# Recurrent attention block: z gates computed ahead and held in SBUF, one fused triangular solve on VectorE, and mixing by 32x32 blocks

**Trace summary.** One profiled execution on the slowest core, in us unless ns is written; L12 is line 12 of the kernel. 1 busy time (PEld: TensorE's weight loads), 2 busy tenths in 40 slices (PEclk: granted clock), 3 DMA queues, 4 the chain that ended last, 5 costly groups with the idle time before them and its releaser, 6 DMA issues.

```text
span 421.2 us, 6458 instructions; the slowest of 8 cores (411.2 to 421.2 us)
## 1 busy us (share of the span) xinstructions
PE 335.2 (80%) x2126; PEld 272.4 (65%) x2126; DVE 328.6 (78%) x557; ACT 237.3 (56%) x604; POOL 240.4 (57%) x290
## 2 busy tenths in 40 slices
PE   0289789954987719436999978989999999678996
PEld 0267667844765507334888857868888887556884
DVE  3929799943699998999889999998888788954111
ACT  3047977849764563143576746657678867633221
POOL 5736468717887875459699995412546444500332
PEclk9999999995898967958999989999999999989999
DMA  5311246182233201602144420351473323000001
GB/s 131 100 50 51 45 99 118 28 162 87 72 66 76 96 0 58 169 1 75 30 116 133 150 75 1 81 147 50 124 177 94 116 72 95 1 2 0 2 0 50
DMA packets 41168, 31.55 MB, mean 75 GB/s; under 512 B 29296, under 2 KB 30384, under 8 KB 40752
## 3 DMA queue, kind: packets, MB, share of 16 engines
q1 hardware_dynamic: 32128, 27.38, 25.0%
q10 hardware_dynamic: 8880, 3.70, 3.2%
q0 software_dynamic: 128, 0.07, 0.1%
HBM read 26.26 MB, written 4.88 MB: 74 GB/s over the span
## 4 chain that ended last, share of the span: by engine, by line
PE 43%; DVE 40%; ACT 6%; DMA 6%; issue 4%; POOL 0%; ACTq 0%; DVEq 0%; SPq 0%
PE psP L695 15%; PE psW L695 12%; DVE conv L1127 10%; DVE mix L310 7%; DVE step_tmp L308 6%; PE psO L695 3%; PE psT L695 3%; DVE ybuf L1212 3%; DVE wlo L1151 2%; DMA prods_t<-prods_d 2%; PE psO L782 2%; DVE wlo L1149 2%; DVE cw_blk L1112 2%; DVE ybuf L1206 2%; DVE y_lo L1216 2%
## 5 line engine op out<-in xcount | busy, mean ns | idle before, releaser
L1127 DVE SCALAR_TENSOR_TENSOR conv<-psP,taps_all,conv 128x496 f32<-128x496 f32 (+2 forms) x126 | 86.8, 710 | 25.4 <-ACT conv L960 24.0
L573 POOL TENSOR_TENSOR rstd<-msq,half 128x4 f32<-128x4 f32 x32 | 35.8, 1118 | 53.3 <-ACT squares_of L1015 53.2
L450 POOL TENSOR_TENSOR wlo<-raw,whi 128x512 fp32r<-128x512 f32 x34 | 44.2, 1302 | 28.6 <-ACT whi L903 28.3
L1127 DVE SCALAR_TENSOR_TENSOR conv<-psW,taps_all,conv 128x496 f32<-128x496 f32 (+2 forms) x66 | 44.1, 706 | 16.5 <-ACT conv L960 16.3
L1001 ACT ACTIVATE gate<-psP 128x512 f32<-128x512 f32 x32 | 19.2, 599 | 63.0 <-PE psP L695 63.0
L1015 ACT ACTIVATE squares_of<-ybuf 128x129 f32<-128x129 f32 x128 | 38.0, 302 | 10.4 <-DVE ybuf L1206 10.4
L310 DVE TENSOR_TENSOR mix<-mix,step_tmp 128x31 f32<-128x31 f32 (+28 forms) x93 | 41.1, 442 | 1.4
L782 PE MATMUL psO<-vtok,mixT 128*128 128x128 f32 x256 | 34.8, 280 | 8.8 <-DVE ybuf L1206 6.3
L782 PEld LDWEIGHTS psO<-vtok,mixT 128*128 128x128 f32 x256 | 34.1, 196 | 11.9 <-issue 6.7
L695 PE MATMUL psP<-xhi,whi 128*128 128x512 f32 x84 | 38.3, 455 | 4.2 <-ACT xhi L919 2.1
L960 ACT ACTIVATE conv<-psP,taps_all 128x512 f32<-128x512 f32 x42 | 28.5, 686 | 20.4 <-PE psP L695 19.9
(11 more groups left out here) (148 smaller groups left out, 884.8 us busy)
## 6 DMA issues: line engine op xcount, KB each, us to landing
raw<-in_w_qk SPq DMA_DIRECT2D x16, 256.0 KB, 3.8
raw<-in_w_v SPq DMA_DIRECT2D x16, 256.0 KB, 3.6
raw<-in_w_z SPq DMA_DIRECT2D x16, 256.0 KB, 3.1
raw<-in_w_o SPq DMA_DIRECT2D x16, 256.0 KB, 3.0
prods_d<-rows ACTq DMA_DIRECT2D x16, 130.0 KB, 4.5
prods_t<-prods_d SPq DMA_DIRECT2D x2, 1040.0 KB, 7.5
mixT<-mix_d SPq DMA_DIRECT2D x32, 64.0 KB, 2.4
raw<-in_w SPq DMA_DIRECT2D x8, 256.0 KB, 3.0
```

The costliest lines, as they stand in the source:

```text
L450: pool.tensor_tensor(lo, raw_of(b), hi.bitcast(F32), ALU.subtract).then_inc(low_pool, 1)
L573: pool.tensor_tensor(rstd[:, h % 4, :], msq[:, h % 4, :], half[:, 0:NQ], ALU.pow).then_inc(rstd_ready, 1)
L1127: dve.scalar_tensor_tensor(d, s, taps_all[:, t, TAPS - 1 - j:TAPS - j], d, ALU.mult, ALU.add).then_inc((tap_1, tap_2, conv_done)[j - 1], 1)
```

**Starting point.**

| | before |
|---|---|
| median of the runs | 422.65 us |
| profiled execution: span of the slowest core | 421.2 us |
| cores, span | 411.2 to 421.2 us |
| PE busy | 335.2 us (80%) |
| DVE busy | 328.6 us (78%) |
| ACT busy | 237.3 us (56%) |
| POOL busy | 240.4 us (57%) |
| chain of waits, by engine | PE 43%, DVE 40%, ACT 6%, DMA 6%, issue 4% |
| convolution taps on DVE (L1127) | 192 of about 0.71 us |
| scaling of y on DVE (L1212) | 32 of 0.801 us |
| squares of y on ACT (L1015) | 128 of 0.302 us |
| low halves of the z weights on DVE (L1151) | 16 of 0.958 us |
| POOL's part of the solve (L308, L310) | 58 + 58, 33.2 + 32.0 us |

**Reference program.**

```python
w = weights[conditions]; xc = einsum('bct,bcd->bdt', x, w)       # per-sequence token mixing
qkv = silu(causal depthwise conv, 4 taps, of xc @ W_qkv.T)       # 16 q, 16 k, 32 v heads of 128
z = xc @ W_z.T                                                  # 32 heads of 128
q, k = l2norm(q), l2norm(k)                                     # each repeated for 2 v heads
beta = sigmoid(xc @ W_b.T); decay = exp(-exp(A_log) * softplus(xc @ W_a.T + dt_bias))
def step(state, (q_t, k_t, v_t, b_t, d_t)):
    state = state * d_t
    state = state + outer(k_t, (v_t - k_t @ state) * b_t)
    return state, q_t @ state                                   # o_t
y = o * silu(z); y = y * rsqrt(mean(y*y) + 1e-6) * norm_w
x = x + y @ W_out.T
h = x @ W.T + adapter(x);  x = x + (fwht(silu(h @ W1.T) * (h @ W3.T))) @ W2.T
```

**Modification.**

- The z products leave the late loop. `Z_AFTER` puts one behind each q/k pair from t = 4 on and three behind each of the six early v pairs, 32 in all; all gates stay in SBUF. The low halves of the z weights go from VectorE to GpSimd.
- The solve runs on VectorE alone, for both value heads in one instruction: 2 x 31 steps of two instructions where there were 93 + 93 on VectorE and 58 + 58 on GpSimd. They are dealt two behind each tap from t = 30 on, and six to a head from head 2 on. For g = 0 the product goes to a PSUM bank (`psW[1]`). The last factor (`beta_out`) is on VectorE too.
- The mixing matrices come back from DRAM compact, and the mixing product is 16 matmuls of 32x32 by 128 for a head, not 4 of 128x128 by 128. The zeroing of `mixT` is gone.
- The squares of the q norms come from q.q products (16 small matmuls), not from an elementwise square and a product with ones; roots are a power on GpSimd.
- The scaling of y runs on ScalarE in four pieces for the first 18 heads. The later v tiles go to heads 0 to 19, and y's stages lie one head further back.
- Four matmuls on a zeroed tile open TensorE's work, and the block matrix of the first mixing is set by four instructions instead of sixteen.
- Products are loaded key by key on `ld_prods` instead of group by group.

```diff
-TILE_AT = {j: j - 8 if j < 21 else j - 4 for j in range(NB, NVH)}
+TILE_AT = {j: j - NB for j in range(NB, NVH)}
...
+Z_FROM, Z_LATE = 4, N_QK + 4
+WARMUP = 4
+V_TURN = 1
+SCALE_ON_ACT = 18
+TWO_Y_BANKS = 22
+Z_PAIRS = {t: 1 if t < N_QK else 3 for t in range(Z_FROM, EARLY, 2)}
+Z_AFTER = [t for t in sorted(Z_PAIRS) for _ in range(Z_PAIRS[t])][:NZ]
+
+SOLVE_FROM, SOLVE_A_TAP, SOLVE_A_HEAD = N_QK - 2, 2, 6
+SECOND_FROM = 2
+W2_AT = EARLY + 20
+GATES_OUT, GATES_IN = 10, 12
...
+DIFFERENCES_AT, PREPARE_AT, BETAS_AT, EXCHANGES = 16, (22, N_QK + 6), EARLY - 1, (EARLY + 1, EARLY + 18)
...
-POOL_LOW = [b for b in BLOCKS if b[0] in ("qk", "v", "up", "lin", "cond")]
-DVE_LOW = [b for b in BLOCKS if b[0] in ("z", "o")]
+POOL_LOW = [b for b in BLOCKS if b[0] != "o"]
+DVE_LOW = [b for b in BLOCKS if b[0] == "o"]
...
-
-            t = slice(max(r, columns.start), columns.stop)
-            n = t.stop - t.start
-            tmp0 = 0 if eng is nc.gpsimd else T * T // 4
-            tmp = step_tmp[:, tmp0:tmp0 + r * n].rearrange("p (s t) -> p s t", s=r)
-            above = mix[:, v, 0:r, t]
-            return (lambda: eng.tensor_tensor(tmp, dec[g][:, v, 0:r, r].unsqueeze(2).broadcast_to([P, r, n]),
-                                              mix[:, v, r, t].unsqueeze(1).broadcast_to([P, r, n]), ALU.mult),
-                    lambda: eng.tensor_tensor(above, above, tmp, ALU.subtract))
-
-
...
+        def leave(g, r):
+
+            n = T - r
+            tmp = (dec_t[0][:, :, :, :].rearrange("p v s t -> p (v s t)") if g else psW[1])[:, 0:NV * r * n].rearrange("p (v s t) -> p v s t", v=NV, s=r)
+            above = mix[g][:, :, 0:r, r:T]
+            return (lambda: nc.vector.tensor_tensor(tmp, dec[g][:, :, 0:r, r].unsqueeze(3).broadcast_to([P, NV, r, n]),
+                                                    mix[g][:, :, r, r:T].unsqueeze(2).broadcast_to([P, NV, r, n]), ALU.mult),
+                    lambda: nc.vector.tensor_tensor(above, above, tmp, ALU.subtract))
...
+            src = mix_d[g, v].rearrange("k (q b) s t -> (b s) k q t", b=QB)
             for part, ks in enumerate((slice(0, FIRST_MIX), slice(FIRST_MIX, GK))):
-                for b in range(QB):
-                    tokens = slice(b * T, (b + 1) * T)
-                    eng.dma_start(mixT[tokens, g, v, ks, :, tokens], src[b][:, ks]).then_inc(ld_mix[g][v][part], 16)
+                eng.dma_start(mixT[:, g, v, ks, :, :], src[:, ks]).then_inc(ld_mix[g][v][part], 16)
+
...
                 after()
                 r, c, w = half_of(h)
-                ins = pool.tensor_tensor(dec[g][:, v, r, c], dec[g][:, v, r, c],
-                                         beta_k_scale[:, v, c].unsqueeze(1).broadcast_to([P, TH, w]), ALU.mult)
-                if v == 0:
+                ins = pool.tensor_tensor(dec[g][:, :, r, c], dec[g][:, :, r, c],
...
-                if k < POOL_SQUARES:
-                    pe.wait_ge(q_sq, k + 1)
-                else:
-                    pe.wait_ge(q_sq_late, k - POOL_SQUARES + 1)
                 for q in range(NQ):
-                    mm = pe.matmul(gram[par][:, q, 2 * T:2 * T + 1], sqq[:, par, q * P:(q + 1) * P], ones[:, 0:1],
-                                   start=True, stop=True)
+                    for b in range(QB):
+                        t0 = q * P + b * T
+                        mm = pe.matmul(gram[par][b * T:(b + 1) * T, q, 2 * T:3 * T], qkT[:, par, 1, t0:t0 + T],
+                                       qkT[:, par, 1, t0:t0 + T], start=True, stop=True)
                 mm.then_inc(prod_mm, 1)
...
+                three(z_bank(i)[:, :], [[x[:, k, q * P:(q + 1) * P] for x in (xhi, xlo)] for k in range(KH)],
                       [[w[:, slot_of(("z", g, k)), :] for w in (whi, wlo)] for k in range(KH)]).then_inc(z_mm, 1)
...
                 for q in range(NQ):
                     cols = slice(q * P, (q + 1) * P)
-                    mm = pe.matmul(psO[h % 2][:, cols], mixT[:, g, v, k, q, :], vtok[:, h % VSLOTS, cols],
-                                   start=True, stop=True)
+                    for b in range(QB):
+                        rows_ = slice(b * T, (b + 1) * T)
+                        mm = pe.matmul(psO[h % 2][rows_, cols], mixT[rows_, g, v, k, q, :], vtok[rows_, h % VSLOTS, cols],
+                                       start=True, stop=True)
                 mm.then_inc(o_mm, 1)
...
+                for i in range(NZ):
+                    if Z_AFTER[i] == t:
+                        z_quad(i)
+            for v in range(NB - 4, NB):
+                turn_v(v)
+            for h in range(NVH + 4):
...
-                    out_proj(h - 3)
-                if h < NVH - NQ:
-                    z_quad(NQ + h)
-                if h in TILE_OF:
-                    turn_v(TILE_OF[h])
+                if h - V_TURN in TILE_OF:
+                    turn_v(TILE_OF[h - V_TURN])
+                if 3 <= h < NVH + 3:
+                    turn_y(h - 3)
+                if h >= 4:
+                    out_proj(h - 4)
                 if h in HAD_AT:
                     for j in range(2):
                         hadamard(2 * HAD_AT[h] + j, h)
...
+            def scale_y(h):
+                act.wait_ge(rstd_ready, h + 1)
+                for q in range(NQ):
+                    y = ybuf[:, h % YBUFS, q, 0:HD]
+                    last = act.activation(y, y, ACT.Copy, scale=rstd[:, h % 4, q:q + 1])
+                last.then_inc(y_scaled, 1)
+
...
-                for b in range(QB):
-                    tokens = slice(b * T, (b + 1) * T)
-                    dve.tensor_copy(cw_blk[tokens, q, tokens], gath[tokens, q, :]).then_inc(cw_set, 1)
+                dve.tensor_tensor(cw_blk[:, q, :].rearrange("p (b t) -> p b t", t=T),
+                                  gath[:, q, :].unsqueeze(1).broadcast_to([P, QB, T]),
+                                  quads[:, :].unsqueeze(2).broadcast_to([P, QB, T]), ALU.mult).then_inc(cw_set, 1)
...
+            def beta_out(g, v):
+                dve.wait_ge(dve_steps, STEPS * (g + 1))
+                for h in range(2):
+                    r, c, w = half_of(h)
+                    ins = dve.tensor_tensor(mix[g][:, v, r, c], mix[g][:, v, r, c],
+                                            gk[:, g, 1, v, r].unsqueeze(2).broadcast_to([P, TH, w]), ALU.mult)
+                ins.then_inc(mix_ready[v], 1)
...
+                if SCALE_ON_ACT + 2 <= h < NVH + 2:
+                    work += [lambda: scale_y(h - 2)]
+                if 3 <= h < NVH + 3:
+                    work += [lambda: rest_y(h - 3)]
```

More of the change, by code:

```diff
@@ L44 @@
 FIRST_MIX = 4
+NZ = NVH // ZH * NQ
 LOOK = 6
-TILE_AT = {j: j - 8 if j < 21 else j - 4 for j in range(NB, NVH)}
+TILE_AT = {j: j - NB for j in range(NB, NVH)}
 TILE_OF = {h: j for j, h in TILE_AT.items()}
[L52 to L73, removed]
+HAD_AT = {h: n for n, h in enumerate(range(NVH - 10, NVH - 10 + FT // 2))}
+BUTTERFLIES_FROM = 27
+Z_FROM, Z_LATE = 4, N_QK + 4
[9 more added lines that the diff above has]
+GATES_OUT, GATES_IN = 10, 12
+PRODUCTS_IN = 8.2
+DIFFERENCES_AT, PREPARE_AT, BETAS_AT, EXCHANGES = 16, (22, N_QK + 6), EARLY - 1, (EARLY + 1, EARLY + 18)
+DECAYS_AT = 22
+BANK_OF, BANK_BEFORE = [], []
+_used = {b: None for b in range(4)}
+for _t in range(N_QK + NVH):
+    _b = _t % 4 if _t < SOLVE_FROM - 2 else min(range(3), key=lambda b: _used[b]) if _t < EARLY else _t % 2
+    BANK_OF.append(_b)
+    BANK_BEFORE.append(_used[_b])
+    _used[_b] = _t
+SCRATCH_FREE = max(t for t in range(EARLY) if BANK_OF[t] == 3) + 1
 def weight_stream():
@@ L212, in build_program @@
         region(0)
[L215 to L219, removed]
+        w1h = [at(gate_at + n * 8192, f"w1_{n}", [P, KH, FF], F32R) for n in range(2)]
+        w3h = [at(gate_at + 16384 + n * 8192, f"w3_{n}", [P, KH, FF], F32R) for n in range(2)]
+        hidh = [at(gate_at + 32768 + n * 16384, f"hid_{n}", [P, FT, NTOK], F32R) for n in range(2)]
+        w2b = at(solve_at + 8192, "w2b", [P, FT, HID])
+        w2a = at(solve_at, "w2a", [P, FT, HID])
+        hads = at(solve_at + 32768, "hads", [P, P])
         w2h = [at(solve_at + 16384 + n * 8192, f"w2_{n}", [P, FT, HID], F32R) for n in range(2)]
@@ L222, in build_program @@
         xT = at(conv_at + 4096, "xT", [P, KH, NTOK])
[L223 to L229, removed]
+        x1h = [xhi, xlo]
+        hTh = [at(mix_at + n * 4096, f"hT_{n}", [P, KH, NTOK], F32R) for n in range(2)]
+        up_s = at(mix_at + 8192, "up_s", [P, 2, NTOK])
+        xa_m = at(mix_at + 12288, "xa_m", [P, NTOK])
         hidf = at(vt_at, "hidf", [P, 2, NTOK])
         outs = at(vt_at + 4096, "outs", [P, KH, NTOK])
+        xah = [at(vt_at + 8192 + n * 2048, f"xa_{n}", [P, NTOK], F32R) for n in range(2)]
         def bank(name):
@@ L385, in gates_in, with load_products @@
                     sp.dma_start(gk[:, g, 1], of_group(betas_d, g)).then_inc(ld_betas, 16)
[L387 to L394, removed]
+            def load_products(k):
+                if k == GK:
```

(136 more changed lines are left out.)

294 lines of the change are left out of this document (120 added, 174 removed).

**Predicted.** VectorE bounds the first solve, TensorE the late loop. Value pairs end near 180 us, as before, the late loop at about 355 instead of 371, the tail stays: 422.65 less 17 us is 405 us, range 386 to 428.

**After the run.** Change in run time: -2.8%.

The changed kernel took 418.75 us in the median of five executions (408.58 to 419.87), the kernel before 422.65. In four of the five executions some cores had a lower granted clock (0.86 to 0.87 for 0.93); the ratio leaves out the three slowest of them, the traced one among them, and the trace is read on cores 0, 1, 4 and 5, which had 0.931 to 0.941. The ratio is 0.9716 (95% interval 0.9638 to 0.9795); it rests on 408.58 and 413.32 us and puts the changed kernel at about 410.6 us. The forecast was 405 us. In the rows, PE is TensorE, PEld its weight loads, DVE VectorE, ACT ScalarE and POOL GpSimd.

The account below looks back on a forecast made before the run.

Parts of the forecast that it names:

- The z products bound the late loop, and moving them ahead is the gain: Late loop, TensorE 46.98 of 50 us busy: 28 z products of 1.39 us, 39 us, move ahead where TensorE had room.
- VectorE's relief: Work taken off VectorE: 14 us of y scaling and 15 us of z low halves.
- With a z product in it, a q/k pair of tiles goes from 4.4 to 5.4 us, some 14 us in all: Q/k stage, TensorE: z product in, ones product replaced; each pair about 5.4 us for 4.4, 14 pairs lose some 14 us.
- The value pairs, the last stage ahead of the loop, end near 180 us, as now: Value pairs before the late loop: VectorE needs about 12 us for them, and they end near 180 us, as before.
- The solve's steps, fused for two heads, take VectorE about 80 us: Solve on VectorE alone: 124 instructions at an estimated 0.65 us each, 80 us in all, no more than before.
- The feared slower outcome: Fused solve steps at 0.9 us or more: 31 us more on VectorE, about 438 us in all; slower had chance 0.17.
- Heads 2 to 13 at about 8 us, 14 to 19 at 5.4, the last at 4: Late loop: heads 2 to 13 about 8 us on VectorE, 14 to 19 some 5.4 on ScalarE, last about 4 on TensorE.
- The block matrix of the first mixing gives 4 to 6 us: Prologue: the 8.08 us for the first mixing's matrix should shrink by 4 to 6 us.

**Why the prediction was right in sign and range, and where its steps missed.**

The main cause of the measured 2.8% (0.9716, 0.9638 to 0.9795) is the late loop, 184.0 us before and 150.5 after. It was held by TensorE and VectorE side by side, with a chain from tile to tile through one PSUM bank, and the change relieves all three. In the kernel before, five sixths of the z matmuls left out shorten the loop by 2.3 us, seven eighths of the columns of VectorE's scaling of y and z low halves by 11.5, both by 20.4. In the changed kernel, one bank for the late tiles in place of two lengthens it by 7.8 us. 20.4 + 7.8 is 28.2 of the 33.5, if effects from two kernels may be added, which no run shows; the rest, with the solve taken off GpSimd and the tiles dealt to other heads in it, was not tried apart. The stages ahead of the loop gave 31.3 us back, and the start won 9.6.

- *The z products bound the late loop, and moving them ahead is the gain.* This step failed. TensorE was busy 46.98 of 50 us there, but VectorE 45.62, and cutting the z products alone left the kernel at 0.9965 of its time (0.9927 to 1.0003). VectorE's busy time in the loop even rose by 10 us with that cut. With VectorE's work cut alone the kernel took 408.91 us, ratio 0.964. The forecast counted VectorE's relief, but as the smaller thing beside the z products.
- *With a z product in it, a q/k pair of tiles goes from 4.4 to 5.4 us, some 14 us in all.* The total, 14.3, came out by luck. The first eight pairs lost 2.8 us together (39.1 to 41.9), since they had taken 4.9 us each before, not 4.4. The other seven lost 11.5, and 8.3 of those are one GpSimd instruction: the power that makes inverse roots took 10.56 us for 64 elements. With a multiplication in its place (0.29 us) the stretch fell from 54.3 to 46.0 us and the kernel to 402.51 us. GpSimd works in order, so the low halves of the next tiles' weights stood behind it, and TensorE waited 9.24 us for one. The forecast had no price for that power. The z products themselves cost these pairs little: with five sixths of their matmuls left out of the changed kernel the fifteen pairs gave back 1.3 us, with the power in place. What remains of the 14.3 is less than the cores differ by in the trace before (40.3 to 46.0 us for the other seven pairs).
- *The value pairs, the last stage ahead of the loop, end near 180 us, as now.* This was the worst miss. Tile 30 came at 112.3 us, later than before (107.6) despite the earlier start, and head 0 at 197.5 against 175.8. From 118 to 154 us VectorE was busy 35.35 of 36 us with the taps and the whole of the first solve, of which GpSimd had a part before and the late loop another. From 154 to 200 us TensorE was the busiest, with 39.07 of 46. From tile 30 to head 0 the kernel took 85.2 us for 68.2; the z products put here cost 6.2 of these 17.0, since without five sixths of their matmuls the stage took 79.0. The other 11 were not tried apart.
- *The solve's steps, fused for two heads, take VectorE about 80 us.* They took 72.2, 0.58 us each for 0.65. The feared slower outcome, 0.9 us or more, did not come (its 438 us lay above the stated range, which ended at 428), and the 32 small mixing instructions of a head took 1.08 us where the 8 large ones had taken 1.05: they overlapped.
- *Heads 2 to 13 at about 8 us, 14 to 19 at 5.4, the last at 4.* Measured: 6.4 us (head 2 to 13), 4.8 (14 to 19) and 3.9 for the last. The loop became 33.5 us shorter where the forecast had 16, and this made up for the start that came too late. With the y scaling of the first 18 heads back on VectorE the kernel took 417.02 us, ratio 0.9847, and the loop 157.5 us, so that move alone is worth 7 us of the loop.
- *The block matrix of the first mixing gives 4 to 6 us.* The start came 9.6 us sooner, but setting that matrix by sixteen copies again cost only 2.0 of it. The forecast read 8.08 us on the chain as the price of the copies; it was a single copy of 32x32, held while GpSimd worked beside it, for the most part on zeroing the mixing matrices, which the change drops too. The sixteen copies took 11.13 us with that zeroing and 4.70 without.

The forecast of 405 us was 6 us from the 410.6 that the ratio gives, by two larger errors that cancelled: head 0 came 21.7 us later than forecast, and the loop was 17.5 us shorter. That the time fell near the forecast was luck; that the change is faster by the loop was foreseen.

VectorE's time for one instruction depends on what GpSimd does beside it, and this is part of the "side by side". In the changed kernel GpSimd's subtractions ran from 133.63 to 137.8 and from 142.00 to 146.3 us, three each time. VectorE at that time, core 0:

```profile
...
133.78 1.64 DVE L309 TENSOR_TENSOR psW<-dec,mix 128x462 f32<-128x462 f32 x1
135.46 0.64 DVE L311 TENSOR_TENSOR mix<-mix,psW 128x462 f32<-128x462 f32 x1
...
139.58 0.67 DVE L309 TENSOR_TENSOR psW<-dec,mix 128x494 f32<-128x494 f32 x1
140.28 0.67 DVE L311 TENSOR_TENSOR mix<-mix,psW 128x494 f32<-128x494 f32 x1
...
143.46 1.67 DVE L309 TENSOR_TENSOR psW<-dec,mix 128x510 f32<-128x510 f32 x1
145.16 0.69 DVE L311 TENSOR_TENSOR mix<-mix,psW 128x510 f32<-128x510 f32 x1
```

The product (the line that writes psW), with both inputs in SBUF, goes from 0.67 to 1.64 us when GpSimd is at work; the subtraction, with one input in PSUM, stays at 0.64 to 0.69. The Trainium skill, GPSIMD Engine Reference, section Specifications, says that GpSimd shares its SBUF interfaces with VectorE, with contention for VectorE instructions that have two SBUF inputs; this trace agrees, with those numbers. In the kernel before, cutting the z products made VectorE's scaling of y slower in the same loop, core 4, before and then with the cut:

```profile
...
L1212 DVE TENSOR_TENSOR ybuf<-ybuf,rstd 128x512 f32<-128x512 f32 x30 | 23.9, 796 | 0.0
```

```profile
...
L1212 DVE TENSOR_TENSOR ybuf<-ybuf,rstd 128x512 f32<-128x512 f32 x30 | 28.9, 962 | 0.1
```

With both inputs in SBUF it took 962 ns for 796, and VectorE's busy time in the loop rose from 164 us to 174 with the same work. Split by what GpSimd did meanwhile: a scaling beside which GpSimd hardly worked took 683 ns before (15 of 30) and 681 with the cut (6 of 30); one beside which it worked throughout took 966 (10) and 1036 (14). The single scaling hardly changed, but more of them fell together with GpSimd's work.

**What to carry to other kernels.**

Where two engines are each about 90% busy in a stage, relieving one gives back only part of what is taken off it, and relieving both can give more than the sum of the two: here 2.3 us for TensorE alone, 11.5 for VectorE alone, 20.4 for both. Before one moves work off the busier one, the second one's busy time in the same stretch is the bound on the gain, and it can rise as the first is relieved: here by 10 us. An instruction new to an in-order engine has to be priced by its own row, and then by what stands behind it in that queue: a power on 64 elements cost 10.56 us and held up weights that had nothing to do with it. An item on the chain of waits is no promise either: the second of two equal powers was on the chain, and taking it away gave nothing, since the engine waited afterwards for something else.

**What the runs showed of the hardware.**

- A power on GpSimd took 10.56 us for 128x64 elements on every core, and 1.08 us for 128x4 (the roots of y); a multiplication of the same 128x64 took 0.29 us.
- An elementwise product on VectorE with both inputs in SBUF took up to 2.4 times as long beside GpSimd's elementwise work (1.64 us for 462 elements, 0.67 us for 494 without it). A PSUM operand spared it that.
- A VectorE copy of 32x32 elements that takes 0.17 us took 8.08 us beside GpSimd's work, from 10.27 to 18.35 us, where GpSimd ran a subtraction and two zeroings back to back from 10.17 to 18.32 us; it ended only behind the last of them.
- A product of VectorE on 64 columns with both inputs in SBUF took 0.22 us where GpSimd hardly worked and 0.93 us where it worked throughout (means of 7 and 13, in the kernel with both cuts).
- A head's mixing as 16 products of 32x32 by 128, one for each block of the diagonal, took TensorE 1.08 us, and as 4 of 128x128 by 128 it took 1.05 us, from the first start to the last end (34.4 and 34.8 us busy for all 32 heads). Each of the small ones is recorded at 268 ns, so they ran beside each other, and leaving out the zero blocks saved no time. The Trainium skill, TensorE: Matmul & The Clock Gate, section Part 3: Packing small matmuls, says that matmuls on different 32x32 tiles of the array run at the same time; the trace agrees, with 32 records of 268 ns in 1.08 us.
- The granted clock, 0.97 from 84 to 98 us, was 0.60 in the mean from 98 to 118 us, where TensorE was busy 9.42 of 20 us (levels 2.4 and 1.2 GHz), and the first matmul after its wait took 0.76 us, where those before the wait took 0.39.
